# One transformer block, attention with exponentials on two engines: VectorE takes a third take in every third head

## The chip, the cores and the metric

The kernel runs on one core of a Trainium2 chip. Its time is the device time of one execution in microseconds (us). Before the change the median of three runs is 762.01 us (761.47 to 763.60).

## The reference

The block is a "macaron" layer over x of 1 x 2048 x 128 in float32: a mixture of experts at half weight, an attention, and the mixture again. The change lies in the attention, whose inputs are rows of the layer-normed x:

```python
query = heads(ct_q @ Wu_q + b) + heads(_rope(ct_q @ Wq_r + b))     # 16 heads of 8 columns
key   = heads(ct_kv @ Wu_k + b) + heads(_rope(x @ Wk_r + b))
value = heads(ct_kv @ Wu_v + b)
attn  = softmax(einsum('bhqd,bhkd->bhqk', query, key) / sqrt(16 + 64 + 64))
out   = einsum('bhqk,bhkd->bhqd', attn, value) ... @ Wo + b
x = x + 0.5 * ffn(layernorm(x)); x = x + attention(layernorm(x)); x = x + 0.5 * ffn(layernorm(x))
```

For each of 16 heads there are 2048 x 2048 scores, so 67 million exponentials in all.

## The kernel before, in words

**Tiles.** Within a head, the scores are made with the keys on the partitions: 16 key tiles (`NT`) of 128 keys, each against 4 chunks (`NC`) of 512 queries. One such 128 x 512 block is a unit. Two units are a take (`TAKE = 2`, two chunks of one key tile), so a head has 32 takes; key tile kt has the takes 2 kt (chunks 0 and 1) and 2 kt + 1 (chunks 2 and 3). A take's scores lie in two PSUM banks; there are three such pairs (`BUFS = 3`), and take t uses pair t % 3.

**Who does what.** TensorE makes the scores (line 1357), two matmuls a take. ScalarE reads a take of 128 x 1024 from PSUM and writes its exponentials to one of six places of a ring in SBUF (line 1429); it does 30 of the 32 takes (`ACT_TAKES`). VectorE does takes 4 and 7 (`DVE_TAKES`): it copies each from PSUM to its half of `U` (line 1461, `copy_scores`), which frees the PSUM pair, and computes the exponentials of both at once in eight steps over 2048 columns (lines 1471 to 1478, `powers`), into `EV`. `U`, `POW` and `EV` lie in the space of `cosT`, `sinT` and `XNT`, by which names they stand in the profile. Its polynomial's leading coefficient sits in the weights: `vslot` has, behind the values of the 16 key tiles, scaled copies of tiles 2 and 3 (line 1452).

**Values.** TensorE multiplies the exponentials of a group with the values (line 1384) and adds into one PSUM bank of the head (`V_BANK`, two banks for three heads). A group is four matmuls, one for each chunk, each onto its own 32 partitions; in the profile each of these float32 matmuls has two records. `ORDER` says after which take's turn a group comes: group 0 after take 2, tile 12 after take 25, VectorE's own (`OWN`: the units of takes 4 and 7) after take 26, tile 15 after take 31. The group `REST` holds the units of tiles 2 and 3 that ScalarE does.

**The order of the work.** TensorE's program is the loop `body`: at turn t it issues the scores of take t + 3, for which it waits until take t has been read out of PSUM (`taken`: `exped` for ScalarE's, `score_copied` for VectorE's), and then the groups of values that are due. Everything on an engine runs in the order written. ScalarE (`exps`) waits for a take's scores and for the group of values that frees the place of the ring, which held the take six places back. VectorE's program for a head (`head`) is: `finish` of the head before (transpose of its 128 x 512 values out of PSUM, line 1486, once all its groups are in), the copy of take 4, `divide` of the head before (reciprocal and multiplication, lines 1492 and 1494), the values of a later head into `vslot` (lines 1451 and 1452), the copy of take 7, and the eight steps. Beside them SyncE loads keys and queries of a later head once scores have passed a count, and GpSimd adds an output bias (line 1678).

**Loops.** Three heads (`SLOTS = 3`) are one body: heads 0 to 2 are written out, a loop runs four bodies, and head 15 stands by itself. Counts of semaphores go by bodies and heads.

Of the kernel before, what the change touches and what calls it, by code (L numbers as in the profile page):

```python
# [27 lines left out]
F32 = mybir.dt.float32  # L28
# [37 lines left out]
H = 16  # L66
# [35 lines left out]
GROUPS = [g for g, _ in ORDER]  # L102
# [87 lines left out]
def macaron_block(nc, ins, const, rope_cos, rope_sin, attn_w, attn_b, attn_rows, out):  # L190
    with ExitStack() as ctx:
# [84 lines left out]
        vslot = sb("vslot", [P, SLOTS, NT + 2, 32], F32)  # L276
# [1042 lines left out]
        def taken_by(t):  # L1319

            done = (score_copied, DVE_TAKES) if t % HEAD_TAKES in DVE_TAKES else (exped, ACT_TAKES)
            return done[0], len(done[1]), t // HEAD_TAKES * len(done[1]) + done[1].index(t % HEAD_TAKES) + 1
# [9 lines left out]
        def group_of_take(th):  # L1332
            for at, g in enumerate(GROUPS):
                if g != OWN and th in [(kt * NC + c_) // TAKE for kt, c_ in group_units(g)]:
                    return at

        def attention_tensor(pe):
# [23 lines left out]
            def taken(n, t):  # L1361

                done, per_head, count = taken_by(t % (SLOTS * HEAD_TAKES))
                n2 = n + t // (SLOTS * HEAD_TAKES)
                pe.wait_ge(done, n2 * (SLOTS * per_head) + count)

            def values(n, v):
                fixed = isinstance(n, int)
                r, at = divmod(v, NT)
                if at == 0:  # L1370
# [4 lines left out]
                if GROUPS[at] == OWN:  # L1375
                    pe.wait_ge(pow_step, (n * SLOTS + (r + 1)) * STEPS)
                for kt, c_ in group_units(GROUPS[at]):
                    t, j = divmod(kt * NC + c_, TAKE)
                    if GROUPS[at] == OWN:
                        weights, powers = vslot[:, r, NT + kt - KA, :], EV[:, c_ * CH:(c_ + 1) * CH]  # L1380
                    else:
                        u = (r * len(ACT_TAKES) + ACT_TAKES.index(t)) % RING_TAKES * TAKE + j
                        weights, powers = vslot[:, r, kt, :], EXP[:, u, :]
                    last = nc.tensor.matmul(PS[32 * c_:32 * c_ + 32, V_BANK[r], :], weights, powers,  # L1384
                                            start=(at == 0), stop=(at == NT - 1))
                last.then_inc(pv, 1)

            def body(n, heads=SLOTS, more=True):

                v = 0  # L1390
                for t in range(heads * HEAD_TAKES):
                    if more or t + BUFS < heads * HEAD_TAKES:
                        scores(n, t + BUFS)
                    else:
                        taken(n, t)
                    while v < heads * NT and v // NT * HEAD_TAKES + ORDER[v % NT][1] == t:
                        values(n, v)
                        v += 1
# [12 lines left out]
        def attention_scalar(act):  # L1411
            def exps(n, e):

                fixed = isinstance(n, int)
                r, at = divmod(e, len(ACT_TAKES))
                t = r * HEAD_TAKES + ACT_TAKES[at]
                act.wait_ge(score, n * (SLOTS * HEAD_TAKES) + (t + 1))
                if not (fixed and n == 0 and e < RING_TAKES):

                    before = e - RING_TAKES  # L1420
                    vb = before // len(ACT_TAKES) * NT + group_of_take(ACT_TAKES[before % len(ACT_TAKES)])
                    act.wait_ge(pv, n * (SLOTS * NT) + (vb + 1))
# [4 lines left out]
                u = e % RING_TAKES * TAKE  # L1427
# [7 lines left out]
            for e in range(SLOTS * len(ACT_TAKES)):  # L1435
                exps(0, e)
            with act.Fori(1, H // SLOTS) as n:
                for e in range(SLOTS * len(ACT_TAKES)):
# [5 lines left out]
        STEPS = 8  # L1444

        def attention_vector(dve):
            def head_values(h, r):
                if not (isinstance(h, int) and h < SLOTS):
                    dve.wait_ge(pv, (h - SLOTS + 1) * NT)
                cols = slice(HD * h, HD * h + HD) if isinstance(h, int) else bass.ds(h * HD, HD)  # L1450
                nc.vector.tensor_copy(vslot[:, r, 0:NT, 0:HD], V[:, :, cols])
                nc.vector.tensor_scalar(vslot[:, r, NT:, 0:HD], V[:, KA:KA + 2, cols], LEAD, None, ALU.mult).then_inc(head_v, 1)

            def copy_scores(h, r, k):

                t = r * HEAD_TAKES + DVE_TAKES[k]
                dve.wait_ge(score, h * HEAD_TAKES + (DVE_TAKES[k] + 1))
                if k == 0 and not (isinstance(h, int) and h == 0):
                    dve.wait_ge(pow_step, h * STEPS)
                b = TAKE * (t % BUFS)  # L1460
                nc.vector.tensor_scalar(U[:, k * TAKE * CH:(k + 1) * TAKE * CH], PS[:, b:b + TAKE, :].rearrange("p b n -> p (b n)"),  # L1461
                                        LOWEST, None, ALU.max).then_inc(score_copied, 1)

            def powers(h):

                def step(k, inst):
                    inst.then_inc(pow_step, 1)
                    dve.wait_ge(pow_step, h * STEPS + k)

                dve.wait_ge(score_copied, h * 2 + 2)  # L1470
# [3 lines left out]

                step(4, nc.vector.scalar_tensor_tensor(EV, U, HORNER[4], U, ALU.add, ALU.mult))  # L1475
                for k in (3, 2, 1):
                    step(8 - k, nc.vector.scalar_tensor_tensor(EV, EV, HORNER[k], U, ALU.add, ALU.mult))  # L1477
                nc.vector.scalar_tensor_tensor(EV, EV, HORNER[0], POW, ALU.add, ALU.mult).then_inc(pow_step, 1)  # L1478

            def finish(h, r):  # L1480


                dve.wait_ge(pv, (h + 1) * NT)
                if not (isinstance(h, int) and h == 0):
                    dve.wait_ge(o_norm, 2 * h)
                nc.vector.transpose(Oq[:, :], PS[:, V_BANK[r], :]).then_inc(o_copied, 1)  # L1486

            def divide(h):
                cols = slice(HD * h, HD * h + HD) if isinstance(h, int) else bass.ds(h * HD, HD)
                t = Oq[:, :].rearrange("p (c m) -> p c m", m=32)  # L1490
                dve.wait_ge(o_copied, h + 1)
                nc.vector.reciprocal(denom[:, :], t[:, :, HD]).then_inc(o_norm, 1)
                dve.wait_ge(o_norm, h * 2 + 1)
                nc.vector.tensor_tensor(A[:, :, cols], t[:, :, 0:HD], bc(denom[:, :].unsqueeze(2), [P, NT, HD]), ALU.mult).then_inc(o_norm, 1)

            def head(h, r, before=True, values=True):

                if before:
                    finish(h - 1, (r - 1) % SLOTS)
                copy_scores(h, r, 0)  # L1500
                if before:
                    divide(h - 1)
# [7 lines left out]
            for h in range(SLOTS):  # L1510
                head_values(h, h)
            with unbounded(mybir.EngineType.DVE, dve, safe_done):
                maxima_vector(dve)
            for r in range(SLOTS):
                head(r, r, before=r > 0)
            with dve.Fori(1, H // SLOTS - 1) as n:
                for r in range(SLOTS):
                    head(n * SLOTS + r, r)
            for h in range(H - SLOTS - 1, H):
                head(h, h % SLOTS, values=h + SLOTS - 1 < H)  # L1520
            finish(H - 1, 0)
            divide(H - 1)

        def project_tensor(pe):
            pe.wait_ge(o_norm, 2 * H)
            pe.wait_ge(exped, H * len(ACT_TAKES))
# [176 lines left out]
```

## Time and profile before

| | |
|---|---|
| median of three runs | 762.01 us |
| the profiled execution's own time | 764.01 us |
| its span | 762.2 us |
| TensorE (PE) busy | 720.5 us, 95% |
| ScalarE (ACT) busy | 624.5 us, 82% |
| VectorE (DVE) busy | 445.4 us, 58% |
| mean granted TensorE clock | 0.978 of 2.4 GHz |

The span runs from the first to the last instruction of the profiled execution, and the time of that execution is longer by what lies around it. Times in rows are counted from the span's start. Attention's exponentials begin at about 173 us and end at about 622 us. In a timeline, instructions of one line that follow each other are merged into one row: start, length from the first start to the last end, engine, line, tiles, count, and in brackets the idle time before it.

### The profile page before, as it was taken

How to read it: one execution, taken by the hardware profiler on the slowest of the kernel's cores; microseconds unless marked ns; L12 is line 12 of the kernel's file. 1: busy time of each engine (PE TensorE's matmuls, PEld its weight loads, DVE VectorE, ACT ScalarE, POOL GpSimd, SP SyncE). 2: the span in 40 equal slices, each digit the busy share in tenths (PEclk: the TensorE clock that was granted, in tenths of full speed). 3: DMA queues.
4: the chain of work that ended last, by engine and by line, in shares of the span. 5: the costliest groups of instructions: out<-in, count | busy, mean ns of one | idle time of the engine just before them, and what ended most of it. 6: DMA issues, size and time to landing. Idle time of an engine off the chain costs nothing.

```text
span 762.2 us, 15006 instructions
## 1 busy us (share of the span) xinstructions
PE 720.5 (95%) x5070; PEld 356.4 (47%) x5071; DVE 445.4 (58%) x613; ACT 624.5 (82%) x895; POOL 202.7 (27%) x194
## 2 busy tenths in 40 slices
PE   8899997988999999999999999999999998999976
PEld 4599986432222222222222222222222235799965
DVE  5622222866596587678669569669559648422212
ACT  6588850547999999999999999999999976488830
POOL 6477772360000000000000000000000001577770
PEclk9999998997999999999999999999999999999996
DMA  9333313153101001001101100100100001111115
GB/s 298 112 95 117 97 50 129 37 163 109 64 18 43 29 16 43 35 9 42 37 9 39 41 15 29 42 21 21 42 0 0 1 1 56 35 51 50 47 49 172
DMA packets 24949, 43.19 MB, mean 57 GB/s; under 512 B 4474, under 2 KB 16222, under 8 KB 23944
## 3 DMA queue, kind: packets, MB, share of 16 engines
q1 hardware_dynamic: 19144, 31.24, 12.6%
q0 software_dynamic: 4608, 8.93, 3.6%
q10 hardware_dynamic: 1152, 2.46, 0.9%
q8 instruction: 25, 0.41, 0.2%
q14 instruction: 20, 0.16, 0.1%
HBM read 30.74 MB, written 12.32 MB: 56 GB/s over the span
## 4 chain that ended last, share of the span: by engine, by line
PE 66%; ACT 9%; issue 8%; DMA 6%; POOL 5%; DVE 4%; SPq 1%; ACTq 1%; POOLq 0%; DVEq 0%
PE PS L1384 27%; PE PS L1357 19%; PE PS L752 10%; ACT shared L1429 7%; PE PS L761 5%; POOL y_dram L886 2%; DMA y_dram<-shared,idx 2%; DMA shared<-xn_dram,idx 1%; DMA shared<-y_dram 1%; POOL shared L1164 1%; PE PS L537 1%; PE PS L958 1%; PE PS L744 1%; DMA q_dram<-shared 1%; POOL shared L1162 1%
## 5 line engine op out<-in xcount | busy, mean ns | idle before, releaser
L1429 ACT ACTIVATE shared<-PS 128x1024 f32<-128x1024 f32 x480 | 443.5, 1107 | 8.1 <-PE PS L1357 7.0
L1384 PE MATMUL PS<-shared,vslot 128*32 128x512 f32 x1920 | 257.2, 608 | 0.1
L1357 PE MATMUL PS<-qslot,kslot 64*128 64x512 f32 x1024 | 204.6, 463 | 6.8 <-ACT shared L1429 6.7
L1357 PEld LDWEIGHTS PS<-qslot,kslot 64*128 64x128 f32 x1024 | 86.5, 185 | 249.3 <-ACT shared L1429 243.1
L1678 POOL TENSOR_TENSOR X<-X,bo_rows 128x128 f32<-128x128 f32 x16 | 28.7, 1796 | 411.4 <-PE PS L1357 411.4
L1477 DVE SCALAR_TENSOR_TENSOR XNT<-XNT,cosT 128x2048 f32<-128x2048 f32 x48 | 112.2, 2338 | 1.6
L752 PE MATMUL PS<-xgT,wcur 128*128 128x128 f32 x864 | 109.5, 276 | 1.9 <-ACT xgT L803 1.8
L860 DVE TENSOR_TENSOR hidT<-PS,sg 128x384 f32<-128x384 f32 x72 | 40.2, 558 | 115.7 <-PE PS L752 65.8
L752 PEld LDWEIGHTS PS<-xgT,wcur 128*128 128x128 f32 x864 | 101.8, 191 | 2.8 <-issue 2.8
L879 POOL DMA_INDIRECT shared<-xn_dram,idx x72 | 69.8, 969 | 46.1 <-DVE idx L675 24.8
L1486 DVE STREAM_TRANSPOSE sg<-PS 128x512 f32<-128x512 f32 x16 | 11.5, 717 | 116.9 <-PE PS L1384 116.9
L886 POOL DMA_INDIRECT y_dram<-shared,idx x72 | 71.7, 996 | 21.9 <-issue 13.1
L811 ACT COPY wcur<-Wgu 128x704 f32 x72 | 55.8, 778 | 23.0 <-DVE woff L682 13.7
L1384 PEld LDWEIGHTS PS<-shared,vslot 128*32 128x32 f32 x1920 | 38.0, 108 | 70.1 <-issue 68.5
L761 PE MATMUL PS<-Wd,hidT 128*128 (+1 forms) x432 | 60.2, 275 | 0.1
L761 PEld LDWEIGHTS PS<-Wd,hidT 128*128 128x128 f32 (+1 forms) x432 | 53.9, 191 | 0.5 <-issue 0.5
L1461 DVE TENSOR_SCALAR cosT<-PS 128x1024 f32<-128x1024 f32 x32 | 39.2, 1224 | 8.2 <-PE PS L1357 7.7
L596 PE MATMUL PS<-zeros_b 128*128 128x512 bf16 x122 | 35.2, 414 | 4.6 <-DVE tri_p L644 1.3
L817 ACT ACTIVATE sg<-PS 128x384 f32<-128x384 f32 x72 | 35.0, 486 | 4.1 <-PE PS L752 3.6
L1472 DVE SCALAR_TENSOR_TENSOR cosT<-sinT,cosT 128x2048 f32<-128x2048 f32 x16 | 36.7, 2292 | 0.6
L1475 DVE SCALAR_TENSOR_TENSOR XNT<-cosT 128x2048 f32<-128x2048 f32 x16 | 36.7, 2292 | 0.5
L1478 DVE SCALAR_TENSOR_TENSOR XNT<-XNT,sinT 128x2048 f32<-128x2048 f32 x16 | 36.7, 2292 | 0.5
(180 smaller groups left out, 503.7 us busy)
## 6 DMA issues: line engine op xcount, KB each, us to landing
kslot<-k_dram SPq DMA_DIRECT2D x30, 256.0 KB
shared<-y_dram SPq DMA_DIRECT2D x16, 256.0 KB, 5.4
qslot<-q_dram SPq DMA_DIRECT2D x31, 128.0 KB
xn_dram<-XN ACTq DMA_DIRECT2D x4, 512.0 KB, 5.1
k_dram<-shared SPq DMA_DIRECT2D x4, 512.0 KB, 3.0
q_dram<-shared SPq DMA_DIRECT2D x8, 256.0 KB, 2.8
Wgu<-in_L_ffn_Wg SPq DMA_DIRECT2D x1, 1584.0 KB, 10.0
Wgu<-in_L_ffn_Wu SPq DMA_DIRECT2D x1, 1584.0 KB, 13.6
```

The lines of the kernel that those rows point to most:

```text
L752: last = nc.tensor.matmul(PS[:, bank, n * P:(n + 1) * P], wcur[:, r % WEIGHTS, half, n * P:(n + 1) * P], xgT[:, r % 2, :], start=True, sto ...
L761: last = nc.tensor.matmul(PS[:, Y_BANK[r % 2], 0:D], hidT[0:w, r % 2, n, :], wd[0:w, bass.ds(off + n * D, D)], start=(n == 0), stop=(n == ...
L811: nc.scalar.copy(wcur[:, j % WEIGHTS, :, 0:F], w[:, bass.ds(off, 2 * F)].rearrange("p (g n) -> p g n", g=2)).then_inc(s.wcur, 1)
L860: nc.vector.tensor_tensor(hidT[:, r % 2, :, :].rearrange("p n t -> p (n t)"), PS[:, UP_BANK[r % 2], 0:HC * P], sg[:, r % 2, :], ALU.mult). ...
L879: nc.gpsimd.indirect_dma_start(xg[:, j % RING, :], None, xn_dram[f], bass.IndirectOffsetOnAxis(idx[:, 0, j:j + 1], 0)).then_inc(s.xg[j % F ...
L886: nc.gpsimd.indirect_dma_start(y_dram[f], bass.IndirectOffsetOnAxis(idx[:, 1, j:j + 1], 0), yt[:, j % RING, :], None, bounds_check=NO_ROW ...
L1357: last = nc.tensor.matmul(PS[:, TAKE * (t % BUFS) + j, :], kslot[rows, r, kt * P:(kt + 1) * P].bitcast(F32R), qslot[rows, r, c_ // RG * CH ...
L1384: last = nc.tensor.matmul(PS[32 * c_:32 * c_ + 32, V_BANK[r], :], weights, powers, start=(at == 0), stop=(at == NT - 1))
L1429: nc.scalar.activation(EXP[:, u:u + TAKE, :], PS[:, b:b + TAKE, :], ACT.Exp, scale=LN2).then_inc(exped, 1)
L1461: nc.vector.tensor_scalar(U[:, k * TAKE * CH:(k + 1) * TAKE * CH], PS[:, b:b + TAKE, :].rearrange("p b n -> p (b n)"), LOWEST, None, ALU.m ...
L1472: step(2, nc.vector.scalar_tensor_tensor(U, POW, -MAGIC, U, ALU.add, ALU.subtract))
L1477: step(8 - k, nc.vector.scalar_tensor_tensor(EV, EV, HORNER[k], U, ALU.add, ALU.mult))
```

## The change

In the second head of each body (`THIRD_HEAD = 1`: heads 1, 4, 7, 10 and 13) VectorE also does take 24 (`THIRD_TAKE`), which is chunks 0 and 1 of key tile 12. ScalarE leaves it out, and its place of the ring stays empty. VectorE copies it, once the eight steps of takes 4 and 7 are done, into the first half of `POW`, and runs the eight steps again at 1024 columns, with the second half of `POW` and the first half of `EV`; the fourth step waits until TensorE has read `EV` for the group OWN. `vslot` has one more scaled tile. Tile 12's group of that head becomes two groups of two matmuls: the rest (chunks 2 and 3) at its old turn, 25, and the late one (chunks 0 and 1) after the turn of take 5 of the next head, behind that head's second group. In that next head VectorE copies take 4 ahead of `finish`; `finish`, `divide` and the values follow it, then the copy of take 7. A body then has 49 groups where it had 48, and the counts are rewritten to go by bodies.

```diff
+THIRD_HEAD, KB = 1, 12
+THIRD_TAKE = KB * NC // TAKE
+REST3, LATE3 = "rest of the third take's tile", "third take"
+LATE_TAKE = 5
...
+VALUES = sorted([(r, REST3 if (r, g) == (THIRD_HEAD, KB) else g, r * HEAD_TAKES + at) for r in range(SLOTS) for g, at in ORDER]
+                + [(THIRD_HEAD, LATE3, (THIRD_HEAD + 1) * HEAD_TAKES + LATE_TAKE)], key=lambda v: v[2])
...
+TAKES_OF = [DVE_TAKES + ((THIRD_TAKE,) if r == THIRD_HEAD else ()) for r in range(SLOTS)]
...
+SCALAR = [(r * len(ACT_TAKES) + i, r * HEAD_TAKES + t) for r in range(SLOTS) for i, t in enumerate(ACT_TAKES)
+          if t not in TAKES_OF[r]]
...
-        vslot = sb("vslot", [P, SLOTS, NT + 2, 32], F32)
+        vslot = sb("vslot", [P, SLOTS, NT + 3, 32], F32)
...
+            if g == REST3:
+                return [(KB, 2), (KB, 3)]
+            if g == LATE3:
+                return [(KB, 0), (KB, 1)]
...
+                if group == LATE3:
+                    pe.wait_ge(pow_step, n * POWERS[SLOTS] + (POWERS[r] + 2 * STEPS))
...
+                    elif group == LATE3:
+                        weights, powers = vslot[:, r, NT + 2, :], EV[:, c_ * CH:(c_ + 1) * CH]
...
+                    before = [take for place, take in SCALAR if place == (at - RING_TAKES) % places]
+                    if before:
+                        act.wait_ge(pv, n * len(VALUES) + (group_of_take(before[0]) - (len(VALUES) if at < RING_TAKES else 0)))
...
+                if r == THIRD_HEAD:
+                    last = nc.vector.tensor_scalar(vslot[:, r, NT + 2:, 0:HD], V[:, KB:KB + 1, cols], LEAD, None, ALU.mult)
...
+            def head(n, r, first=False, values=True):
+
+                half = TAKE * CH
+                if not first:
+                    if r != THIRD_HEAD + 1:
+                        finish(*before(n, r))
+
+                    dve.wait_ge(pow_step, n * POWERS[SLOTS] + POWERS[r])
+                copy_scores(n, r, 0, U[:, 0:half])
+                if not first:
+                    if r == THIRD_HEAD + 1:
+
+                        finish(*before(n, r))
+                    divide(*before(n, r))
                     if values:
-                        head_values(h - 1 + SLOTS, (r - 1) % SLOTS)
-                copy_scores(h, r, 1)
-                powers(h)
+                        m, q = before(n, r)
+                        head_values(m + 1, q)
+                copy_scores(n, r, 1, U[:, half:])
+
+                powers(n, r, 1, U, POW, EV)
+                if r == THIRD_HEAD:
+                    dve.wait_ge(pow_step, n * POWERS[SLOTS] + (POWERS[r] + STEPS))
+                    copy_scores(n, r, 2, POW[:, 0:half])
+                    own = [i for i, (q, g, _) in enumerate(VALUES) if (q, g) == (r, OWN)][0]
+                    powers(n, r, 2, POW[:, 0:half], POW[:, half:], EV[:, 0:half],
+                           lambda: dve.wait_ge(pv, n * len(VALUES) + (own + 1)))
```

## Rows read from the trace of the kernel before

**Rows 1.** The page's first part: engine, busy us, share, instructions.

```profile
PE 720.5 (95%) x5070; PEld 356.4 (47%) x5071; DVE 445.4 (58%) x613; ACT 624.5 (82%) x895; POOL 202.7 (27%) x194
```

**Rows 2.** The page's costliest groups: busy us, mean ns, idle before, releaser.

```profile
L1429 ACT ACTIVATE shared<-PS 128x1024 f32<-128x1024 f32 x480 | 443.5, 1107 | 8.1 <-PE PS L1357 7.0
...
L1384 PE MATMUL PS<-shared,vslot 128*32 128x512 f32 x1920 | 257.2, 608 | 0.1
...
L1486 DVE STREAM_TRANSPOSE sg<-PS 128x512 f32<-128x512 f32 x16 | 11.5, 717 | 116.9 <-PE PS L1384 116.9
```

**Rows 3.** Busy time of each engine in one head (PE, PEld, DVE, ACT, POOL, PEclk).

```profile
315.61:343.45 27.84, 27.52 (x196) 7.86 (x197) 20.11 (x15) 27.70 (x31) 1.86 (x1) 1.00 0.08 30
```

**Rows 4.** Timeline of ScalarE in that head: start, length, instructions merged.

```profile
315.61 1.06 ACT L1429 ACTIVATE shared<-PS 128x1024 f32<-128x1024 f32 x1
...
322.41 14.78 ACT L1429 ACTIVATE shared<-PS 128x1024 f32<-128x1024 f32 x16
...
335.99 2.11 ACT L1429 ACTIVATE shared<-PS 128x1024 f32<-128x1024 f32 x2
...
337.80 2.13 ACT L1429 ACTIVATE shared<-PS 128x1024 f32<-128x1024 f32 x2
```

**Rows 5.** Timeline of TensorE in that head: start, length, instructions merged.

```profile
318.98 1.07 PE L1384 MATMUL PS<-shared,vslot 128*32 128x512 f32 x8
...
319.98 0.97 PE L1357 MATMUL PS<-qslot,kslot 64*128 64x512 f32 x6
...
320.88 1.06 PE L1384 MATMUL PS<-shared,vslot 128*32 128x512 f32 x8
...
337.75 0.91 PE L1357 MATMUL PS<-qslot,kslot 64*128 64x512 f32 x4
...
341.01 0.73 PE L1357 MATMUL PS<-qslot,kslot 64*128 64x512 f32 x4
...
341.67 1.06 PE L1384 MATMUL PS<-shared,vslot 128*32 128x512 f32 x8
```

**Rows 6.** Timeline of VectorE in that head and into the next.

```profile
319.82 0.25 DVE L1492 RECIPROCAL denom<-sg 128x16 f32<-128x16 f32 x1
...
320.75 1.23 DVE L1461 TENSOR_SCALAR cosT<-PS 128x1024 f32<-128x1024 f32 x1
...
322.01 1.23 DVE L1471 TENSOR_SCALAR sinT<-cosT 128x2048 f32<-128x2048 f32 x1
...
329.19 7.08 DVE L1477 SCALAR_TENSOR_TENSOR XNT<-XNT,cosT 128x2048 f32<-128x2048 f32 x3
...
336.31 2.29 DVE L1478 SCALAR_TENSOR_TENSOR XNT<-XNT,sinT 128x2048 f32<-128x2048 f32 x1
...
346.63 1.21 DVE L1461 TENSOR_SCALAR cosT<-PS 128x1024 f32<-128x1024 f32 x1
```

**Rows 7.** Groups of VectorE by line, two narrower instructions.

```profile
L1115 DVE SCALAR_TENSOR_TENSOR shared<-PS,ab,sinT 128x512 f32<-128x512 f32 x8 | 6.0, 751 | 0.3
...
L1452 DVE TENSOR_SCALAR vslot<-V 128x16 f32 (+1 forms) x16 | 2.7, 169 | 0.0
```

**Rows 8.** Stretches and TensorE timeline ahead of and at attention's start.

```profile
165.50:169.00 3.50, 1.47 (x6) 0.40 (x5) 2.03 (x3) 2.29 (x4) 1.66 (x2) 1.00 0.76 195
...
169.00:172.50 3.50, 3.44 (x9) 0.95 (x9) 2.31 (x12) 1.49 (x3) 0.00 (x0) 0.52 0.45 120
...
172.50:176.00 3.50, 2.25 (x12) 0.91 (x10) 0.00 (x0) 2.47 (x3) 0.00 (x0) 0.99 0.80 258
...
176.00:179.30 3.30, 2.88 (x14) 0.76 (x14) 1.23 (x1) 2.29 (x3) 0.00 (x0) 0.50 0.09 29
...
177.16 1.93 PE L1384 MATMUL PS<-shared,vslot 128*32 128x512 f32 x8
...
179.03 1.65 PE L1357 MATMUL PS<-qslot,kslot 64*128 64x512 f32 x6
...
180.60 1.93 PE L1384 MATMUL PS<-shared,vslot 128*32 128x512 f32 x8
```

More of the change, by code:

```diff
@@ L1329, in group_units, with group_of_take @@
                 return [(KA, 0), (KA, 1), (KA + 1, 2), (KA + 1, 3)]
+            if g == REST3:
+                return [(KB, 2), (KB, 3)]
+            if g == LATE3:
+                return [(KB, 0), (KB, 1)]
             return [(g, c_) for c_ in range(NC)]
[L1332 to L1335, printed above, removed]
+        def group_of_take(t):
+            r, th = divmod(t, HEAD_TAKES)
+            for i, (head, g, _) in enumerate(VALUES):
+                if head == r and g not in (OWN, LATE3) and th in [(kt * NC + c_) // TAKE for kt, c_ in group_units(g)]:
+                    return i + 1
         def attention_tensor(pe):
@@ L1395, in body @@
                         taken(n, t)
-                    while v < heads * NT and v // NT * HEAD_TAKES + ORDER[v % NT][1] == t:
-                        values(n, v)
-                        v += 1
+                    for v, (_, _, after) in enumerate(VALUES):
+                        if after == t:
+                            values(n, v)
             pe.wait_ge(v_done, 4)
@@ L1441, in attention_scalar, with before @@
                 exps(H // SLOTS, e)
-        STEPS = 8
         def attention_vector(dve):
[L1447 to L1450, printed above, removed]
-                nc.vector.tensor_copy(vslot[:, r, 0:NT, 0:HD], V[:, :, cols])
[L1452 to L1459, printed above, removed]
+            def before(n, r):
+                return (n, r - 1) if r else (n - 1, SLOTS - 1)
@@ L1478, in powers, with finish @@
                 nc.vector.scalar_tensor_tensor(EV, EV, HORNER[0], POW, ALU.add, ALU.mult).then_inc(pow_step, 1)
[L1480 to L1485, printed above, removed]
+            def finish(n, r):
+                dve.wait_ge(pv, n * len(VALUES) + COMPLETE[r])
+                if not (isinstance(n, int) and n == 0 and r == 0):
+                    dve.wait_ge(o_norm, 2 * number(n, r))
@@ L1496, in head @@
[L1496 to L1502, printed above, removed]
-                    if values:
-                        head_values(h - 1 + SLOTS, (r - 1) % SLOTS)
-                copy_scores(h, r, 1)
-                powers(h)
+                dve.wait_ge(o_norm, number(n, r) * 2 + 1)
+                nc.vector.tensor_tensor(A[:, :, columns(n, r)], t[:, :, 0:HD], bc(denom[:, :].unsqueeze(2), [P, NT, HD]), ALU.mult).then_inc(o_norm, 1)
@@ L1508, in attention_vector @@
             dve.wait_ge(v_done, 4)
             dve.wait_ge(pads, 4)
-            for h in range(SLOTS):
-                head_values(h, h)
+            for r in range(SLOTS):
+                head_values(0, r)
             with unbounded(mybir.EngineType.DVE, dve, safe_done):
@@ L1514, in attention_vector @@
             for r in range(SLOTS):
-                head(r, r, before=r > 0)
+                head(0, r, first=r == 0)
             with dve.Fori(1, H // SLOTS - 1) as n:
                 for r in range(SLOTS):
-                    head(n * SLOTS + r, r)
+                    head(n, r)
             for h in range(H - SLOTS - 1, H):
-                head(h, h % SLOTS, values=h + SLOTS - 1 < H)
-            finish(H - 1, 0)
-            divide(H - 1)
+                head(*divmod(h, SLOTS), values=h + SLOTS - 1 < H)
+            finish(*divmod(H - 1, SLOTS))
+            divide(*divmod(H - 1, SLOTS))
         def project_tensor(pe):
             pe.wait_ge(o_norm, 2 * H)
-            pe.wait_ge(exped, H * len(ACT_TAKES))
+            pe.wait_ge(exped, H // SLOTS * len(SCALAR) + len(ACT_TAKES))
             for g in range(4):
```

83 lines of the change are left out of this document (49 added, 34 removed).

## The prediction

> **What bounds the kernel now.** I read the page's busy times first, then the groups by line, then one head's stretch, then the three engines' timelines in it. The page gives PE 720.5 us and ACT 624.5 of 762.2 [rows 1]: both look full. ScalarE's exponentials are 480 activations, with 8.1 us of idle time in all before them; VectorE's 16 transposes, one a head, have 116.9 us of idle time before them, all for TensorE's values matmuls: 7.3 us a head [rows 2]. One head takes 27.84 us (315.61 to 343.45) and has 27.70 us of ACT busy in it, 27.52 of PE, 20.11 of DVE, at a granted clock of 1.00 [rows 3]. Which of the two full engines sets the pace is read from the starts. From 322.41 to 335.99 are 15 steps of ScalarE, 0.905 us each, and they do not vary; from the head's first, 315.61, to 322.41 are 7 steps in 6.80 us, where 7 x 0.905 would be 6.33 [rows 4]. So ScalarE runs at its own pace except around the two takes that VectorE takes, which cost it 0.23 us each. TensorE needs less: a group of values is followed by the next scores after 1.00 us (318.98 to 319.98), two takes of scores take 0.66 (341.01 to 341.67): 1.66 us for two takes, against 1.81 of ScalarE [rows 5]. ScalarE is the bound, TensorE 8% behind it.
>
> What the averages hide is the order. PSUM holds three takes (BUFS = 3), TensorE issues in program order, and the scores of take t+3 wait until take t is read out. A late reader of one take stops TensorE, and then ScalarE two takes later.
>
> **The change, part by part.** It concerns heads 1, 4, 7, 10 and 13: five times.
>
> *Removed.* One activation, 0.905 us [rows 4]. That is the whole gain: 5 x 0.9 = 4.5 us at most, and 5 x (0.905 - 0.23) = 3.4 us if a third VectorE take costs ScalarE what the other two do.
>
> *The copy of take 24.* I take head 5's rows for such a head, as all heads have one pattern. Take 24 is the 23rd activation of the head, the one at 335.99 (22 activations are before it, 7 + 15 steps). It is read out 1.2 later (the two at 335.99 end after 2.11, a step of 0.905 and 1.2), at 337.2, and TensorE's scores of take 27 follow at 337.75, behind a group [rows 4, 5]. In the changed kernel VectorE reads it, but only behind the eight steps of its own two takes, which run from 322.01 and end with the step at 336.31 that takes 2.29: at 338.6 [rows 6]. The copy takes 1.22 (as at 320.75), so take 24 is free at 339.87 and take 27's scores come at 339.9, 2.15 us later than now. ScalarE meanwhile has takes 25 and 26, which it starts no later than now, and is then out of work until the new scores are through, 0.5 later (the two takes at 341.01 last 0.73, with 0.66 to the next start and the second 0.34 behind the first: some 0.4 to 0.5 a take), at 340.45; now it starts take 27 one step after take 26, at 337.80 + 0.90 = 338.70. So **1.75 us are lost there, with the removed activation already counted**. Behind it TensorE has a backlog: scores 28, then tile 12's rest at 340.6, scores 29, OWN at 342.0 to 343.0, scores 30. The late half group is an extra group: its own cost is bounded by 0.5 us (half of four matmuls) and 1.0 (a full group). In a group the passes lie on each other: 8 matmul records of 608 ns mean in 1.06 us [rows 2, 5], so fewer of them should not be shorter; I take 1.0 for either half. Take 30's scores are ready at 343.5, ScalarE would want them at 343.15. From there its two activations and TensorE's next run and group go on one behind the other (0.9 a step), and the next head starts at 345.35, not 343.45: **+1.9 us**.
>
> *The third take's eight steps*, half as wide. No row shows them at 1024 elements. A 16-element instruction takes 0.169, a 512-element one with two operands 0.75, the 2048-element ones 2.29 (two operands) and 1.23 (one) [rows 6, 7]. Half of what lies above 0.17 gives 1.23 and 0.70; the bounds are half (1.15, 0.61) and no saving at all. Three 2048-wide steps take 7.08, 2.36 each, half-wide 1.27. The sum: 2 x 0.70 + 3 x 1.23 + 3 x 1.27 = 8.9, with gaps of 0.04 9.2 us. The fourth step writes EV's half and waits for OWN, done at 343.05 in the walk, where the first three steps end at 342.55: 0.5 more. They end at 349.55. This fits between two heads' work (7.3 us of idle and more) only by running 4.2 us into the next head.
>
> *The next head, take 4's copy.* It is at 346.63 now, 3.2 us after that head's start [rows 6]; now it comes at 349.6, done at 350.8. With the head 1.9 later, scores 7 would want to start at 350.05 (they are the second take of the run at 319.98, so 4.7 after the head's start at 315.61); they start at 350.87: 0.8 late.
>
> *The late group, finish and take 7's copy.* In the order, take 7's copy stands behind finish and divide of the head before, and these now behind the late group, which stands behind scores 8 and the next head's second group: scores 8 at 351.2, that group 351.55, the late group 352.55 to 353.6, scores 9 at 353.55. Then VectorE: transpose 0.72, reciprocal to the copy's start 0.93 (319.82 to 320.75), the added 16-column instruction's price of 0.12 to 0.17, gaps: the copy starts at 355.5 and ends at 356.7 [rows 6]. Nothing was behind this chain before, as the transpose came ahead of take 4. Scores 10 come at 356.75 and ScalarE starts take 10 at 357.3. Now it starts it 7.7 us after the head's start (322.41 + 0.90 - 315.61), which would be 353.05: **+4.2 us**. While TensorE works the backlog off (REST, then tile 4, one behind the other), take 13 is late by another 0.4: **+0.4**. The head's own eight steps then end at 373.2, ScalarE's take 26 at 373.1, and OWN stands behind that: level, no more loss.
>
> *Other edits.* The larger vslot and the ring place left empty cost nothing: ScalarE's waits for values look six places back and those groups are done. SP's loads wait for scores and keep their order.
>
> Sum of these: 5 x (1.9 + 4.2 + 0.4) = **+32.5 us**. With the half groups at 0.5 and the half-wide steps at half, 5 x 5.2 = +26.
>
> *The clock.* Twice a time TensorE is idle: 337.8 to 339.9, 2.1 us, and 354.0 to 356.75, 2.7 us. In attention the clock is 1.00 now. Just ahead of it there is a stretch with PE busy 1.47 of 3.5 us, and the next stretch had 0.52, the lower level of 1.2 GHz; another with 2.25 of 3.5 was followed by 0.50 [rows 8]. The new pauses are of that size, and how they lie to the moments at which the clock is set differs from head to head, so I take it that half of the ten bring it down. At the lower level a group takes 1.87 us (177.16 to 179.03) and three takes 1.57 (179.03 to 180.60), 3.44 together against 1.00 + 0.90 at the higher (318.98, 319.98, 320.88), 1.8 times [rows 5, 8]; two takes and a group take 3.0, ScalarE 1.81, so 0.40 of such a stretch is lost, 1.4 us where the low level lasts as long as in the one row (3.5), 2.7 where as long as in the other two (176.0 on). Five times 1.4 is **+7 us**; the ends are 0 and 10 x 2.7 = 27. The Trainium skill says in "TensorE: Matmul & The Clock Gate" (Part 1) that activity releases the throttle and puts the lower state under idle or cold; by an engine that must be idle throughout, neither pause would count, which is the first rival below, while the two rows just named show a fall behind stretches that were partly busy.
>
> Against the profiled execution (764.0 us around a span of 762.2) the sum gives 803.5; the median of the three runs is 762.0, 2.0 lower, so the forecast is **801.5 us**.
>
> **The rivals.** *The clock holds.* For it: each pause has full work on both sides. Against: rows 8. 762.0 + 32.5 = 794.5.
>
> *Only the first pause counts.* The late group's chain would be hidden by takes 8 and 9 that ScalarE still has. It has 1.8 us of them and the chain, from the late group on, needs over 4: against it. 762.0 + 5 x (1.9 + 0.8) = 775.5.
>
> *Faster.* VectorE's steps end before ScalarE would have come to take 24 plus the three buffers' play, so that the copy stops nobody, and the late group's chain is hidden. It decides at 338.6 against the 337.2 less a copy of 1.22 at which the reader has to be free: 2.6 us are missing, and the next head must take the rest as well. 762.0 - 3.4 = 758.6. For it: ScalarE is the bound and VectorE has 7.3 us idle a head, 21.9 in three, against 10.4 added (1.2 and 9.2).
>
> *It does not do what it says*, or both effects cancel: ScalarE's relief meets TensorE's extra group, 762.0.
>
> **How the numbers follow.** Forecast with some falls of the clock 0.53 (own range 792 to 813); the clock holds 0.27 (784 to 797, its lower part with the cheap ends of the unknown costs); only the first pause 0.05; faster 0.06; same 0.03; more than 813 (the clock low behind nearly every pause) 0.06. A measurement of this kernel tells 0.3%, 2.3 us, from no change. Range 784 to 813, leaving out 0.20. Faster 0.06, same 0.03, slower 0.91.
>
> **What would show it.** In the profile after: 475 activations; in heads 1, 4, 7, 10, 13 an idle time of about 2.5 us of ScalarE before take 27, released by TensorE, and of TensorE for VectorE's copy; in heads 2, 5, 8, 11, 14 take 4's copy some 4.2 us after the head's start and take 10 near 12 us after it; the copies' idle time on VectorE near zero. Three heads take 90 us where they took 83.5. The clock row shows 9s and less within attention. It is wrong if the copy of take 24 starts within 0.1 us of its scores, if half-wide steps cost the same as wide ones (then more is lost), or if the late group and finish do not hold take 7's copy.

## The result, and the profile after

The changed kernel takes 803.88 us (median of four runs, 801.22 to 805.98), the kernel before 761.74 beside it: a ratio of 1.0553, 95% interval 1.0528 to 1.0577. The forecast was 801.5 us in a range of 784 to 813. The profiled execution takes 805.98 us around a span of 804.1.

From the page of the changed kernel: the engines' busy times, the granted clock in 40 slices, and the three groups that answer to [rows 1, 2], with the scores' matmuls beside them (busy us, mean ns of one, idle before them and its main releaser):

```profile
PE 737.9 (92%) x5070; PEld 359.7 (45%) x5071; DVE 495.9 (62%) x663; ACT 624.3 (78%) x890; POOL 200.8 (25%) x194
...
PEclk7999998999999999899999999999999999999997
...
L1462 ACT ACTIVATE shared<-PS 128x1024 f32<-128x1024 f32 x475 | 443.6, 1084 | 48.8 <-PE PS L1383 47.7
L1417 PE MATMUL PS<-shared,vslot 128*32 128x512 f32 x1900 | 263.2, 617 | 0.1
L1383 PE MATMUL PS<-qslot,kslot 64*128 64x512 f32 x1024 | 208.9, 470 | 33.1 <-DVE cosT L1503 15.6
...
L1527 DVE STREAM_TRANSPOSE sg<-PS 128x512 f32<-128x512 f32 x16 | 11.5, 717 | 95.8 <-PE PS L1417 95.8
```

Five activations are gone, and ScalarE's idle time rose from 8.1 to 48.8 us: 40.7 of the span's 41.9. It waits for TensorE's scores (L1383). Of their own 33.1 us of idle time 15.6 ended with a copy of take 4 or 7 (into cosT) and another 10.8 with the copy of take 24 (into sinT). Before, they waited 6.8 us in all, for ScalarE:

```profile
L1357 PE MATMUL PS<-qslot,kslot 64*128 64x512 f32 x1024 | 204.6, 463 | 6.8 <-ACT shared L1429 6.7
```

The transposes lost only 21 of their 117 us of idle time: VectorE was not full, it was late.

The first pause, in the timeline of the changed kernel (head 4; start, length, instructions merged, idle before and its releaser):

```profile
317.27 0.91 PE L1383 MATMUL PS<-qslot,kslot 64*128 64x512 f32 x4
317.68 2.29 DVE L1521 SCALAR_TENSOR_TENSOR XNT<-XNT,sinT 128x2048 f32<-128x2048 f32 x1
317.89 1.94 ACT L1462 ACTIVATE shared<-PS 128x1024 f32<-128x1024 f32 x2 [0.26 <-PE PS L1383]
318.11 1.06 PE L1417 MATMUL PS<-shared,vslot 128*32 128x512 f32 x8
320.10 1.23 DVE L1503 TENSOR_SCALAR sinT<-PS 128x1024 f32<-128x1024 f32 x1
...
321.38 0.73 PE L1383 MATMUL PS<-qslot,kslot 64*128 64x512 f32 x4 [2.20 <-DVE sinT L1503]
321.92 1.94 ACT L1462 ACTIVATE shared<-PS 128x1024 f32<-128x1024 f32 x2 [2.08 <-PE PS L1383]
322.04 1.92 PE L1417 MATMUL PS<-shared,vslot 128*32 128x512 f32 x4
```

VectorE's last own step ends at 319.97, the copy of take 24 follows at 320.10 and ends at 321.32; TensorE had nothing it might do from 319.18 to 321.38, and ScalarE, with takes 25 and 26 done, idles for 2.08 us. The group behind the pause takes 1.92 us: the clock has just fallen.

The second pause, in the head behind it:

```profile
331.17 1.22 DVE L1521 SCALAR_TENSOR_TENSOR XNT<-XNT,sinT 128x1024 f32<-128x1024 f32 x1
...
332.52 1.23 DVE L1503 TENSOR_SCALAR cosT<-PS 128x1024 f32<-128x1024 f32 x1
...
333.80 0.73 PE L1383 MATMUL PS<-qslot,kslot 64*128 64x512 f32 x4 [0.61 <-DVE cosT L1503]
334.46 1.07 PE L1417 MATMUL PS<-shared,vslot 128*32 128x512 f32 x8
...
335.35 1.03 PE L1417 MATMUL PS<-XNT,vslot 128*32 128x512 f32 x4
336.30 0.50 PE L1383 MATMUL PS<-qslot,kslot 64*128 64x512 f32 x2
336.51 0.72 DVE L1527 STREAM_TRANSPOSE sg<-PS 128x512 f32<-128x512 f32 x1 [2.77 <-PE PS L1417]
...
338.21 1.23 DVE L1503 TENSOR_SCALAR cosT<-PS 128x1024 f32<-128x1024 f32 x1
...
339.49 1.22 PE L1383 MATMUL PS<-qslot,kslot 64*128 64x512 f32 x4 [2.68 <-DVE cosT L1503]
340.40 1.94 ACT L1462 ACTIVATE shared<-PS 128x1024 f32<-128x1024 f32 x2 [2.53 <-PE PS L1383]
```

This is read from top to bottom as one chain: the third take's last step, take 4's copy, scores 7 and 8, the second group, the late pair (reading XNT, 335.35), the transpose, take 7's copy at 338.21, scores 10. VectorE itself waits 2.77 us in the middle of it, for the late pair.

The clock, from busy times by stretches of the same execution (stretch, length, PE, PEld, DVE, ACT, POOL, granted clock, DMA, GB/s):

```profile
318.60:322.00 3.40, 1.20 (x12) 0.30 (x4) 3.24 (x3) 1.31 (x3) 0.00 (x0) 1.00 0.00 0
322.00:325.40 3.40, 3.40 (x12) 0.68 (x14) 1.97 (x3) 2.52 (x3) 0.00 (x0) 0.50 0.00 0
...
335.70:339.10 3.40, 1.10 (x6) 0.19 (x2) 2.41 (x7) 1.02 (x1) 0.00 (x0) 1.00 0.14 55
339.10:342.50 3.40, 3.01 (x12) 0.70 (x12) 3.33 (x3) 1.94 (x2) 0.00 (x0) 0.50 0.06 19
```

Behind each of these two pauses the clock is at the lower level, 1.2 GHz, and then back. Behind attention's first head it fell eight times in this execution, with all five first pauses and three of the second. Before, it did not fall there. What a fall stretches also lies on VectorE's path: the fourth step of the third take waits for the group OWN (five waits, 2.1 us each, from the waits of the changed kernel between 190 and 660 us: total, times, longest):

```profile
DVE XNT L1518 <- PE PS L1417: 10.4, 5, 2.2
```

### The profile page after: what moved, and what is told of

Same layout as the page of the kernel before. It is cut to its first block, busy times and chain, and to the rows that moved or that the text cites. A ratio compares the mean times of both kernels' runs of the same rounds, so it can differ in the third digit from the quotient of the medians.

```text
span 804.1 us, 15087 instructions
## 1 busy us (share of the span) xinstructions
PE 737.9 (92%) x5070; PEld 359.7 (45%) x5071; DVE 495.9 (62%) x663; ACT 624.3 (78%) x890; POOL 200.8 (25%) x194
## 4 chain that ended last, share of the span: by engine, by line
PE 58%; DVE 21%; ACT 5%; issue 5%; DMA 4%; POOL 4%; SPq 1%; ACTq 0%; DVEq 0%; POOLq 0%
PE PS L1417 21%; PE PS L1383 15%; PE PS L770 11%; DVE XNT L1520 7%; PE PS L779 5%; ACT shared L1462 4%; DVE cosT L1503 2%; DVE XNT L1518 2%; DVE XNT L1521 2%; POOL y_dram L904 2%; DMA y_dram<-shared,idx 2%; DVE cosT L1515 1%; PE PS L614 1%; DMA shared<-y_dram 1%; PE PS L555 1%
## 5 line engine op out<-in xcount | busy, mean ns | idle before, releaser
L1462 ACT ACTIVATE shared<-PS 128x1024 f32<-128x1024 f32 x475 | 443.6, 1084 | 48.8 <-PE PS L1383 47.7
L1417 PE MATMUL PS<-shared,vslot 128*32 128x512 f32 x1900 | 263.2, 617 | 0.1
L1383 PE MATMUL PS<-qslot,kslot 64*128 64x512 f32 x1024 | 208.9, 470 | 33.1 <-DVE cosT L1503 15.6
L1383 PEld LDWEIGHTS PS<-qslot,kslot 64*128 64x128 f32 x1024 | 87.0, 187 | 282.2 <-ACT shared L1462 236.7
L1733 POOL TENSOR_TENSOR X<-X,bo_rows 128x128 f32<-128x128 f32 x16 | 26.8, 1672 | 454.1 <-PE PS L1383 454.1
L1521 DVE SCALAR_TENSOR_TENSOR XNT<-XNT,sinT 128x2048 f32<-128x2048 f32 (+1 forms) x21 | 42.8, 2038 | 0.7
L614 PE MATMUL PS<-zeros_b 128*128 128x512 bf16 x122 | 37.5, 440 | 4.1 <-DVE tri_p L662 1.3
```

The source lines that it names most:

```text
L1383: last = nc.tensor.matmul(PS[:, TAKE * (t % BUFS) + j, :], kslot[rows, r, kt * P:(kt + 1) * P].bitcast(F32R), qslot[rows, r, c_ // RG * CH ...
```

## The experiments

Head lengths are the clearest measure: from the start of a head's first scores to those of the next. Before, each is 27.83 to 27.89 us from the second head on. The table gives how much longer the five heads with the third take (1, 4, 7, 10, 13) and the five behind them (2, 5, 8, 11, 14) got, from each kernel's profiled execution, as means; falls of the clock are those behind attention's first head:

| kernel | time, us | before beside it | ratio, 95% interval | third-take heads | heads behind | falls of the clock |
|---|---|---|---|---|---|---|
| changed | 803.88 | 761.74 | 1.0528 to 1.0577 | +3.63 | +4.86 | 8 |
| e1 copy alone | 786.49 | 763.30 | 1.0276 to 1.0344 | +4.81 | 0.0 | 5 |
| e2 late group alone | 785.18 | 763.30 | 1.0247 to 1.0314 | 0.0 | +4.57 | 4 |
| e3 finish behind | 789.04 | 763.30 | 1.0294 to 1.0361 | +3.64 | +1.81 | 5 |
| e4 copy early | 803.81 | 763.30 | 1.0503 to 1.0565 | -0.08 | +8.54 | 9 |
| e5 warm | 795.47 | 762.23 | 1.0392 to 1.0465 | +2.12 | +4.03 | 0 |
| e6 pairs at 25, 27 | 768.82 | 762.23 | 1.0050 to 1.0104 | +1.16 | 0.0 | 0 |
| e8 pairs at 12, 14 | 765.48 | 761.58 | 1.0019 to 1.0058 | +0.54 | 0.0 | 0 |
| v1 rearranged | 765.84 | 762.23 | 1.0013 to 1.0056 | -0.07 | +0.81 | 0 |
| v2 groups spread | 767.51 | 761.58 | 1.0038 to 1.0089 | -0.07 | +1.05 | 0 |
| e7 v1 without the pair | 761.07 | 761.58 | 0.9967 to 1.0005 | -0.07 | +0.17 | 0 |

The first head of attention is 29.1 to 30.5 us long from one kernel to the next, also where nothing in it differs, so differences of a microsecond between two profiled executions are not read. The heads are those of one execution, the times are medians: the profiled execution of the changed kernel was the slowest of its four, that of e5 the fastest of its six.

### e1: the copy alone

```diff
-    powers(n, r, 2, POW[:, 0:half], POW[:, half:], EV[:, 0:half], ...)     # the third take's eight steps
-LATE_TAKE = 5      # turn of the next head
+LATE_TAKE = 27     # turn of the same head
```

> Of the change only the copy of take 24 behind VectorE's own eight steps is kept: its own eight steps are left out, the late pair of values matmuls (which reads stale exponentials) comes at turn 27 of the same head, and finish is where it was. Theory (the first pause by itself, its cause being the copy's place behind the steps): an idle time of TensorE of about 2.1 us before the scores of take 27 in the five heads, +1.9 us a head from it and +0.4 from the pair's extra group, and a fall of the clock behind most of them, +1.4 each: 762 + 5 x 2.3 + 7 = 780, 774 without a fall. Rival 1, the three PSUM pairs play it down and nothing is lost: 759 to 762. Rival 2, the changed kernel's whole loss comes from VectorE having too much to do (ten more microseconds in three heads), so that a copy alone costs nothing: 762.

Measured 786.5, 23 us above before, with TensorE idle for 2.1 to 2.2 us ahead of take 27 in each of the five heads and a fall of the clock with each. The pause needs only the place of the copy, not the third take's steps: both rivals fall. It is 6.5 us more than expected; the heads are 1.2 us longer than the changed kernel's same heads, which have no pair at turn 27. Behind the pause TensorE has a backlog, ScalarE waits for its scores at takes 29, 30 and 31, and the pair's 0.98 us (321.21 to 322.19 in head 4) is added whole.

### e2: the late group and the order of finish alone

```diff
-TAKES_OF = [DVE_TAKES + ((THIRD_TAKE,) if r == THIRD_HEAD else ()) for r in range(SLOTS)]
+TAKES_OF = [DVE_TAKES for r in range(SLOTS)]      # and no third steps
```

> Of the change only the late group and the order of the next head are kept: ScalarE does take 24 as before (its exponentials are not used), VectorE has no third steps, the late pair (reading stale exponentials) comes after turn 5 of the next head, and finish, divide and the values stand behind take 4's copy and ahead of take 7's. Theory (the second pause by itself, its cause being finish behind the late group and take 7's copy behind finish): TensorE idle for about 2.7 us before the scores of take 10 in the five next heads, take 10 late by 3.2 us and take 13 by 0.4 more, a fall of the clock behind three of five: 762 + 5 x 3.6 + 4 = 784. Rival, the second pause needs VectorE to come late with take 4, as it is then behind the third steps: within 3 us of 762.

Measured 785.2 where 784 was expected: TensorE idle for 2.4 to 2.7 us before take 10 in the five heads (2.1 in the last). A late group with finish behind it and a copy behind finish makes this pause, even with VectorE otherwise on time.

### e3: finish behind take 7's copy

```diff
+                if r == THIRD_HEAD + 1:
+                    copy_scores(n, r, 1, U[:, half:])      # ahead of finish, divide, values
```

> The changed kernel with one edit: in the head after, finish, divide and the values stand behind take 7's copy instead of ahead of it. Theory: the second pause goes. What is left is the first with its clock falls (3.6 us of head length measured in the trace after) and take 4's and take 7's copies 0.8 and 0.4 us late: 762 + 5 x (3.6 + 1.0) = 785, so 19 less than the changed kernel. Rival, VectorE's work as such is the bound in the two heads, so that the order matters little: within 4 us of 804.

Measured 789.0, 15 us less than the changed kernel, the second pause gone. The heads behind keep 1.8 us where 1.0 was expected. The extra group on TensorE was left out there; v1 and e7 below put such a group at 0.64 us, so most of the difference may be that, but it was not tested at this turn.

### e4: the copy of take 24 earlier

```diff
+        third = wcur[...]      # space of its own for the third take: scores, powers, exponentials
...
+                early = lambda i: copy_scores(n, r, 2, third[:, 0, :]) if r == THIRD_HEAD and i == 8 else None
+                powers(n, r, 1, U, POW, EV, between=early)      # the copy ahead of the eighth step
```

> The changed kernel with the third take in space of its own and its copy between the seventh and the eighth of VectorE's own steps, some 2.3 us earlier, so that the first pause goes. Theory A (the two losses add up): 804 - 5 x 3.6 = 786. Theory B (VectorE's chain, own steps, third steps, take 4's copy, late group, finish, take 7's copy, runs through without a gap and its end alone sets when take 10 can start, so the first pause only lay inside it): the chain is as long as before less the 0.5 us wait for OWN, take 4's copy now comes 3 us late in its head, a new idle time of TensorE of 2 us or more before the scores of take 7: 804 - 5 x 0.5 = 801, somewhat less if the clock falls less often. The working puts B first.

Measured 803.8, near theory B's 801: the first pause is gone, the five heads are back at 27.8 us, and the time is where it was. The heads behind are 8.5 us longer, as much as both were together (3.63 + 4.86 = 8.49). The timeline of e4, head 5:

```profile
327.00 1.23 DVE L1524 SCALAR_TENSOR_TENSOR wcur<-wcur 128x1024 f32<-128x1024 f32 x1
327.10 0.51 PE L1384 MATMUL PS<-qslot,kslot 64*128 64x512 f32 x2
328.35 1.22 DVE L1504 TENSOR_SCALAR cosT<-PS 128x1024 f32<-128x1024 f32 x1
329.63 0.73 PE L1384 MATMUL PS<-qslot,kslot 64*128 64x512 f32 x4 [2.02 <-DVE cosT L1504]
...
331.47 1.93 PE L1418 MATMUL PS<-wcur,vslot 128*32 128x512 f32 x4
...
333.53 0.72 DVE L1530 STREAM_TRANSPOSE sg<-PS 128x512 f32<-128x512 f32 x1 [3.96 <-PE PS L1418]
...
335.58 1.23 DVE L1504 TENSOR_SCALAR cosT<-PS 128x1024 f32<-128x1024 f32 x1
...
336.86 0.73 PE L1384 MATMUL PS<-qslot,kslot 64*128 64x512 f32 x4 [2.74 <-DVE cosT L1504]
```

The pause has moved to scores 7, 2.02 us, where the changed kernel had 0.61. The third take's steps stand between two copies in VectorE's program, so the time from its own steps to take 7's copy is one chain, and a pause inside it costs little by itself. How little is told at an equal clock: from the start of head 4, take 4's copy of the next head starts after 34.25 us in e4 and after 35.03 in e5 below, which keeps the pause but not the falls. So the earlier copy shortens the chain by 0.8 us, where theory A needed over 2. In e4 itself that gain went to the clock. It fell nine times, one fall lasting three times as long as the others, and one falls into the chain: the late pair takes 1.93 us where the changed kernel had 1.03, and VectorE waits 3.96 us for it where it waited 2.77.

### e5: dummy matmuls in the pauses

```diff
+                    if heads == SLOTS and t == THIRD_HEAD * HEAD_TAKES + 23:
+                        pe.wait_ge(o_copied, n * SLOTS + 1)
+                        keep_warm(5, V_BANK[0])
+                    if heads == SLOTS and t == (THIRD_HEAD + 1) * HEAD_TAKES + 6:
+                        pe.wait_ge(o_copied, n * SLOTS + 2)
+                        keep_warm(6, V_BANK[1])
```

> The changed kernel with dummy matmuls of zeros (five and six, 128 x 512 in bfloat16, into the PSUM bank that is free then) in TensorE's two pauses; in the second they wait for the transpose of finish. Theory: the eight falls of the clock seen in attention in the trace after stop or get rare, and each is worth 1.4 us of head length (the second heads with a fall were 5.0 to 5.6 us longer than before, those without 3.9 and 4.2): 804 - 8 x 1.4 = 793. Rival 1, the pauses are VectorE's alone and what the low clock costs is absorbed by the waits that follow: 800 to 804. Rival 2, the dummies delay the scores behind them: over 804.

Measured 795.5, 8.4 us less than the changed kernel. From the timeline of e5, the first pause:

```profile
315.49 1.25 PE L614 MATMUL PS<-zeros_b 128*128 128x512 bf16 x5
316.47 1.23 DVE L1509 TENSOR_SCALAR sinT<-PS 128x1024 f32<-128x1024 f32 x1
...
317.75 0.73 PE L1383 MATMUL PS<-qslot,kslot 64*128 64x512 f32 x4 [1.01 <-DVE sinT L1509]
318.29 1.94 ACT L1468 ACTIVATE shared<-PS 128x1024 f32<-128x1024 f32 x2 [2.09 <-PE PS L1383]
318.41 1.05 PE L1417 MATMUL PS<-shared,vslot 128*32 128x512 f32 x4
```

ScalarE waits as long as in the changed kernel (2.09 us, 2.08 there), since it waits for VectorE's copy; but the group behind takes 1.05 us, not 1.92. The clock did not fall behind attention's first head in this execution. Third-take heads are 1.5 us shorter than in the changed kernel, and of the heads behind, the three that had a fall (5, 11, 14) by 1.4 each, the other two by 0.0. So a fall costs 1.4 to 1.5 us. All eight come to 11.7 us of the heads' lengths; by the medians, over several executions of both kernels, the clock is worth 8.4.

### e6 and e8: an extra group alone

The edits are written against the changed kernel, of which they take back everything but the two pairs, which both read ScalarE's exponentials.

```diff
-THIRD_HEAD, KB = 1, 12
+THIRD_HEAD, KB = 1, 6            # e8 alone: tile 6, whose group is at turn 14
-LATE_TAKE = 5
+LATE_TAKE = 27                   # e6; in e8 it is 12; both of the same head
-TAKES_OF = [DVE_TAKES + ((THIRD_TAKE,) if r == THIRD_HEAD else ()) for r in range(SLOTS)]
+TAKES_OF = [DVE_TAKES for r in range(SLOTS)]
```

> The kernel before with one edit: tile 12's group of each second head of a body is two groups of two matmuls, at turns 25 and 27, all of it ScalarE's. Theory (TensorE has 8% of slack, and a pair takes as long as a group of four): each of the five pairs takes 0.96 to 1.0 us, and the time is within 2 us above 762. Rival, TensorE is as much the bound as ScalarE: 762 + 5 x 1.0 = 767.

> As e6 (ScalarE does all, one group of the second head in two pairs), with tile 6's group at turns 12 and 14 instead of tile 12's at 25 and 27. Theory (TensorE's slack is usable only where turns without a group are near; behind turn 11 there are two, at 25 to 28 none was left once 27 was taken): the five heads get 0.3 us longer or less where they got 1.17 longer in e6, so 762 to 764. Rival, an extra group costs the same wherever it stands, as TensorE is level with ScalarE: 768 to 769.

e6 measured 768.8 against 762.2, near its rival's 767, but not for the rival's reason. TensorE's timeline in e6, turns 24 to 28 of head 4, and ScalarE's behind it:

```profile
309.85 0.90 PE L1383 MATMUL PS<-qslot,kslot 64*128 64x512 f32 x4
310.68 1.05 PE L1413 MATMUL PS<-shared,vslot 128*32 128x512 f32 x4
311.66 0.51 PE L1383 MATMUL PS<-qslot,kslot 64*128 64x512 f32 x2
312.10 1.06 PE L1413 MATMUL PS<-XNT,vslot 128*32 128x512 f32 x8
313.09 0.49 PE L1383 MATMUL PS<-qslot,kslot 64*128 64x512 f32 x2
313.52 1.05 PE L1413 MATMUL PS<-shared,vslot 128*32 128x512 f32 x4
314.50 0.49 PE L1383 MATMUL PS<-qslot,kslot 64*128 64x512 f32 x2
...
314.62 3.86 ACT L1458 ACTIVATE shared<-PS 128x1024 f32<-128x1024 f32 x4 [0.76 <-PE PS L1413]
```

A pair (four records) takes 0.98 us to the next scores, as a group of four matmuls does (0.99). A turn with a group is 0.43 of scores and 0.99 of group, 1.42 us, and ScalarE needs a new take every 0.905; the kernel lives from turns without a group in between. But what ScalarE waits for at take 30 (314.62) is not scores: those were through at 313.58. The wait is released by L1413, the values. Take 30 goes to the ring's place of take 24, and in e6 take 24's exponentials are read by the pair at turn 27, which ends at 314.57, where before tile 12's whole group read them at turn 25. All five heads have this wait (3.8 us in all), and take 30 starts 0.9 us later in its head than before (27.72 against 26.80). So most of e6's +1.16 us is the place of the ring, held two turns longer, and e6 does not price TensorE's work.

e8 does. There the pair of take 12 stands at turn 12, no wait of ScalarE behind the first head ends with values, and all are for scores (2.2 us, 12 times). The extra 0.98 us of TensorE costs +0.54 a head, not the 0.3 expected, and 765.5 us not the 762 to 764: TensorE had room for a little under half of the group.

### v1, e7 and v2: the copies at their times

In v1 the third take has its own space; take 24 is copied ahead of VectorE's own eighth step, the next head's takes 4 and 7 ahead of the third take's sixth and seventh; the late pair comes after turn 12, finish behind the third head's own steps.

```diff
+                    def next_copies(i):
+                        if i == COPY_AT[0]:      # 6
+                            copy_scores(n, r + 1, 0, U[:, 0:half])
+                        if i == COPY_AT[1]:      # 7
+                            copy_scores(n, r + 1, 1, U[:, half:])
+                    powers(n, r, 2, third[:, 0, :], third[:, 1, :], third[:, 2, :], between=next_copies)
```

> The changed kernel rearranged: the third take has space of its own, its copy stands between the seventh and the eighth of VectorE's own steps, the next head's takes 4 and 7 are copied between the third take's steps (ahead of its sixth and seventh), the late group comes after turn 12 of the next head, finish, divide and values of the second head behind the third head's own steps, and in the third head tile 13's group comes at turn 27 and OWN at 28. Theory (the loss is the places of the three copies, not VectorE's amount of work): no pause of TensorE over 1 us in attention, and the removed activation shows: 762 - 5 x (0.9 - 0.25) + up to 1.5 for take 7's copy, 0.4 us late = 759 to 761. Rival, VectorE is too full with three takes in such a head: over 770, with idle time of TensorE released by VectorE.

Measured 765.8: 38 us less than the changed kernel with the same work on each engine, no pause of TensorE over 0.6 us in attention behind its first head, no fall of the clock. So the loss was the order of the work, not VectorE's load, and v1's rival falls: the three copies at their times, and with them the late pair and finish further back. But 759 to 761 was expected and v1 is 0.35% slower than the kernel before (1.0013 to 1.0056). The row of ScalarE's activations in v1's page, to be held against [rows 2]:

```profile
L1466 ACT ACTIVATE shared<-PS 128x1024 f32<-128x1024 f32 x475 | 442.2, 1078 | 13.1 <-PE PS L1387 10.7
```

> The rearranged kernel v1 without the late pair: take 24's exponentials are made by VectorE but never multiplied with values. Theory (what v1 still loses, 0.8 us in each head behind the third take, is the extra group on TensorE, which in that head has 17 groups for 32 takes): the five heads fall back to 27.9 us, and the time is 3.6 + 0.5 below v1's distance, at 761 to 762; so even without its group a third take is worth under 1 us of time. Rival 1, the 0.8 us come from the copies or from OWN's later turn: within 1 us of v1 (766). Rival 2, the pair hid the whole gain of the removed activations: 758 to 759.

Measured 761.1, 0.9986 of before (0.9967 to 1.0005), no difference that can be told. The heads behind fall from +0.81 to +0.17: 0.64 of v1's loss is the extra group, and rival 1 falls. Rival 2, a hidden gain of 3 us, is not there either.

> v1 with the groups behind the late pair spread in the third head (tiles 6 to 12 at turns 15, 16, 18, 20, 22, 24, 26). Theory (v1's waits of ScalarE behind turns 15 and 18 come from groups at 11, 12, 14 and 15): the third heads take 28.2 us instead of 28.65, the time is 2 us below v1, level with the kernel before within 0.3%. Rival, the ring's six places then hold ScalarE up: as v1 or longer.

Measured 767.5; the heads behind are +1.05, not shorter. Spreading the later groups only moved the waits: ScalarE's step behind take 18 went from 1.18 us to its own pace, the one behind take 31 from 1.03 to 1.51. The wait ahead of take 16 stayed (1.32 in both). The theory of v2 falls, its outcome is the rival's, but the ring is not the cause: behind attention's first head every wait of ScalarE for a take in v2 is released by scores (6.8 us, 28 times), none by values.

## Why the prediction was right, point by point

The places of the two pauses and their lengths hold, and the sum without the clock does within 0.4 us a head. Two steps do not: the ceiling put on the gain, and the count of the clock's falls in the profiled execution. And one thing was not seen, that the two pauses lie on one chain.

*The bound.* ScalarE first, TensorE 8% behind: the pace was right, but the 8% is an average of which an extra group could use under half (e8). The ceiling of 3.4 us for the gain, and with it the 758.6 of the "faster" rival, was too high for another reason. With every pause gone the third-take heads win 0.07 us, not 0.67 (v1, e7). ScalarE's step from take 23 to take 25 is 1.44 us in v1, 0.5 over its pace: scores 25 stand behind the group of turn 21, as in the kernel before, where ScalarE came for them a step later. No arrangement tried gets under the kernel before.

*The copy of take 24.* Foreseen: scores 27 2.15 us late and +1.9 us a head. The pause is 2.1 to 2.2 us in all five, and the head is +2.12 us without falls of the clock (e5).

*The half-wide steps.* Foreseen 1.23 and 0.70 us; the rows have 1225 and 694 ns, the three inner ones 1.26 apart (1.27). The wait for OWN was put at 0.5 us and is 0.55 in e5; in the changed kernel the fall of the clock made it 2.1. The late pair's price was taken as a whole group's: 0.95 us in the changed kernel's rows above. The Trainium skill ("TensorEngine Tiling (Array Packing)", Key Properties) says that tiles work independently and in parallel; by that two column tiles cost what four do, and the trace agrees (0.98 against 0.99 us in e6).

*Take 4's copy, the late group, finish, take 7's copy.* Foreseen +4.2 and +0.4, 4.6 together; without falls the heads behind are +4.03 (e5). The pause before scores 10 was given as 2.7 us and is 2.68. Take 4's copy came 4.2 us after the head's start and take 10 12.0 us after it, as written; but the second holds a fall of the clock, and in e5 it is 11.7 (+4.0, not +4.2). The term is 0.6 too large; where the rest lies was not traced. What the prediction did not say is how its terms hang together. The two pauses have causes of their own and add up, as e1 and e2 show. But both lie on one chain of VectorE, and e4 shows that taking the first away by an earlier copy leaves the chain only 0.8 us shorter.

*The clock.* Foreseen five falls of 1.4 us, 7 us; measured eight in the profiled execution at 1.4 to 1.5, 11.7 us, and 8.4 us between the medians of e5 and the changed kernel. The price was right and the count too low for this execution; the others' falls were not counted. 801.5 stayed 2.4 us under the result. That half of the pauses count was a choice without a row behind it. The first rival is settled by the rows: PE was busy 1.20 and 1.10 of 3.40 us, and the level was the lower one behind both. By the Trainium skill ("TensorE: Matmul & The Clock Gate", Part 1) the lower state belongs to an idle or cold engine; here a partly busy one had it too, and the measurement decides.

The sum: foreseen 5 x 6.5 + 7 = 39.5; measured by heads 5 x (2.12 + 4.03) = 30.7 and 11.7 of the clock, 42.4, less 1.3 of the first head, which leaves 0.8 elsewhere, against 41.9 of the span. The two errors (1.8 too much, 4.7 too little) have opposite signs, so that 801.5 lies as near as it does is in part luck. Three heads, foreseen at 90 us, take 93.0 in this execution and 90.1 in e5.

*The rivals.* "The clock holds", 794.5, is what e5 makes true: 795.5. "Only the first pause" and "faster" did not happen; the second pause stands alone in e2.

## What to carry to other kernels

When an engine that is not the bound takes over work from the one that is, ask first where in its program the read-out stands that frees the shared buffer: a copy queued behind a long chain of steps stops the producer, whatever the averages of idle time say. Copies that free PSUM belong between the steps of a long computation, in space of their own; that, with the late pair and finish moved back as well, was worth 38 us here. And count the slack of the second-busiest engine by turns, not over a head: an extra group of two matmuls takes as long as one of four, and cost 0.5 to 0.6 us a head (e8, v1 against e7), more than the removed activation gave. Before a group is moved to a later turn, ask also which place of the ring it holds: in e6 two turns cost 0.9 us a head.

## What the runs showed of the hardware that was not expected

- Taking away five pauses of TensorE of 2.1 us left the time where it was (e4, 803.81 against 803.88): the idle time came back in the next heads, with nine falls of the clock for eight.
- Pauses of 2.1 to 2.7 us in an otherwise full TensorE were followed by its lower level, 1.2 GHz, in eight of ten cases, each at 1.4 to 1.5 us of time; five or six dummy matmuls of zeros in them (1.25 and 1.47 us) kept it at 2.4 GHz in the profiled execution of e5 and saved 8.4 us by the medians.
